# Two graph layers on eight cores: projection from a transposed input, earlier reloads, node gates in halves

### What is the reference?

```python
# x: (4096, 128) nodes, adj: (4096, 4096) zeros and ones; all float32
h = relu(layernorm(x))                       # over the 128 features
h = h @ W.T                                  # first layer: graph attention
scores = (h * attn_src).sum(-1)[None, :] + (h * attn_dst).sum(-1)[:, None]
s = where(scores > 0, scores, 0.2 * scores) * mask
e = exp(s - s.max(1)) * mask
x = x + elu((e / (e.sum(1) + 1e-8)) @ h)
h = relu(layernorm(x))                       # second layer, diagonals of adj taken out
node_support = adj_norm @ h
edge_output = gru_cell(node_support, h, edge weights)
edge_support = mean over 3 heads of gat_head(h, adj_norm, ...)
node_output = gru_cell(edge_support, h, node weights)
x = x + de * edge_output + dn * node_output  # de, dn: the diagonals of adj

def gru_cell(x, hstate, ...):
    r = sigmoid(ir + hr); z = sigmoid(iz + hz)
    n = tanh(inn + r * hn)
    return (1 - z) * n + z * hstate
```

### What does the change do?

The host also passes x transposed, in groups of 512 columns. TensorE centres a group by one product with the matrix (identity minus 1/128), ScalarE applies relu, and the scale by the inverse deviation moves behind the projection, into `keep`; `norm` and `turn` go. Statistics are taken in three batches (groups 0-1, 2-4, 5-7) instead of two. The four small weight loads go to ScalarE's DMA queue; the mask loads wait for group 6 of x instead of group 7. The layout of x, and of the stored features, is by group. Two of GpSimd's block clears stand among its mask loads. The first three feature reloads wait for their own score sums, not for all of them. The last divide, the products, the node gates and the mix run in two halves of 256 columns, and TensorE adds the two cells' parts while turning them; the output is scaled, added and stored in halves.

```diff
+    EDGES = (0, 2, 5, NG)
     F1 = F + 1
...
+        def at_r(b):
+            return bank[4 + b][:, 0:2 * P]
+        def at_z(b):
+            return bank[4 + b][:, 2 * P:4 * P]
+        def at_es(b):
+            return bank[2 + b][:, 0:2 * P]
+        def at_in(b):
+            return bank[(7, 1)[b]][:, 0:2 * P]
+        def at_turn(b):
+            return bank[(7, 0)[b]][:, 0:2 * P]
+        def at_y(k):
+            return bank[2 + k // 2][:, 2 * P + k % 2 * P:3 * P + k % 2 * P]
+        def side(b):
+            return slice(b * 2 * P, (b + 1) * 2 * P)
...
+            def rows8(c):
+                sp.dma_start(xg[:, :, :].rearrange("p (g k) f -> p g (k f)", g=2),
+                             x[2 * c:2 * c + 2].rearrange("g p k f -> p g (k f)")).then_inc(xg_in, 16)
+            for q in range(NG):
+                sp.dma_start(xts[:, q * CW:(q + 1) * CW], x_t[q]).then_inc(xt_in[q], 16)
+                sp.dma_start(xs[:, q * Q:(q + 1) * Q, :], x[q]).then_inc(x_in[q], 16)
...
+            def h1_back(k):
+                rows = slice(k * Q2, (k + 1) * Q2)
+                sp.dma_start(h1f[:, rows, :], h1_d[k]).then_inc(h1_in[k], 16)
+            sp.wait_ge(h1_stored, 16 * (C1 - 1))
+            for k in range(C1 - 1):
+                sp.wait_ge(part_summed, k + 1)
+                h1_back(k)
...
             sp.wait_ge(sums_done, 1)
-            for k in range(4):
-                rows = slice(k * Q2, (k + 1) * Q2)
-                sp.dma_start(h1f[:, rows, :], h1_d[:, rows, :]).then_inc(h1_in[k], 16)
-            sp.wait_ge(y_ready, 1)
-            sp.dma_start(out, y).then_inc(y_stored, 16)
-            sp.wait_ge(y_stored, 16)
+            h1_back(C1 - 1)
+            for b in range(2):
+                sp.wait_ge(y_ready, 2 * (b + 1))
+                sp.dma_start(out[:, 2 * b:2 * b + 2, :], y[:, 2 * b:2 * b + 2, :]).then_inc(y_stored, 16)
+            sp.wait_ge(y_stored, 32)
 
...
-            pool.wait_ge(x_in[NG - 1], 16)
+            pool.wait_ge(x_in[NG - 2], 16)
             for n in range(G1):
                 load_mask(n)
-            for n in range(G1, C1 * G1):
-                load_mask(n)
-
             whole = mask[:, :, :, :]
-            pool.wait_ge(const_ready, 4)
-            for c in range(C1):
+            def clear(c):
                 blocks = bass.AP(tensor=whole.tensor, offset=whole.offset + (c * T + c * Q2) * TB,
                                  ap=[whole.ap[0], [TB + P, Q2], [1, P]])
                 pool.wait_ge(w_done, (c + 1) * T)
                 pool.tensor_tensor(blocks, blocks, off[:, :].unsqueeze(1).to_broadcast([P, Q2, P]), ALU.mult,
                                    saturate=False)\
                     .then_inc(cleared, 1)
+            pool.wait_ge(const_ready, 4)
+            for n in range(G1, C1 * G1):
+                load_mask(n)
+                if n == 2 * G1 + 1:
+                    clear(0)
+                if n == 3 * G1 + 2:
+                    clear(1)
+            clear(2)
+            clear(3)
 
...
-            def norm(q):
-                act.wait_ge(norm_ready, 1 if q < FIRST else 2)
-                if q >= 2:
-                    act.wait_ge(turned, q - 1)
-                for k in range(2):
-                    t = q * Q + k
-                    act.activation(h0[:, q % 2, k, :], xs[:, t, :], ACT.Identity, bias=shift[:, t:t + 1],
-                                   scale=rstd[:, t:t + 1]).then_inc(h0_act, 1)
-
             def copy(q):
-                act.wait_ge(turned, q + 1)
+                act.wait_ge(centered, q + 1)
                 if q >= 2:
                     act.wait_ge(h_done, q - 1)
                 act.activation(h0t[:, q % 2, :], bank[q % 2], ACT.Relu).then_inc(h0t_ready, 1)
 
             def keep(q):
                 act.wait_ge(h_done, q + 1)
-                act.activation(hx[:, q * Q + 2:q * Q + 4, :], projected(q, 1), ACT.Copy).then_inc(kept_act, 1)
-
+                act.wait_ge(rstd_ready, batch_of(q) + 1)
+                for k in range(2):
+                    t = q * Q + 2 + k
+                    act.activation(hx[:, t, :], projected(q, 1)[:, k, :], ACT.Copy, scale=rstd[:, t:t + 1])\
+                        .then_inc(kept_act, 1)
+            act.dma_start(w0_s[:, :], w0).then_inc(w0_in, 16)
+            act.dma_start(att_s[:, 0:1], att_src.rearrange("a f -> f a")).then_inc(w0_in, 16)
+            act.dma_start(att_s[:, 1:2], att_dst.rearrange("a f -> f a")).then_inc(w0_in, 16)
+            act.dma_start(w0tu[:, 0:F], w0_t).then_inc(w0_in, 16)
+            copy(0)
             root(0)
-            norm(0)
-            for q in range(1, NG):
-                if q == FIRST:
-                    root(1)
-                norm(q)
-                copy(q - 1)
-                if q >= 2:
-                    keep(q - 2)
-            copy(NG - 1)
-            keep(NG - 2)
-            keep(NG - 1)
+            copy(1)
+            copy(2)
+            keep(0)
+            copy(3)
+            keep(1)
+            root(1)
+            copy(4)
+            keep(2)
+            copy(5)
+            keep(3)
+            root(2)
+            copy(6)
+            keep(4)
+            copy(7)
+            for q in range(5, NG):
+                keep(q)
...
-            keep_agg(H - 1)
-            act.wait_ge(es_done, 1)
-            act.activation(n_t, bank[2], ACT.Copy, scale=1.0 / H).then_inc(n_ready, 1)
+            for b in range(2):
+                act.wait_ge(agg_turned, H + b)
+                act.activation(agg_t[H - 1][:, side(b)], at_turn(b), ACT.Copy).then_inc(aggt_ready, 1)
+            for b in range(2):
+                act.wait_ge(es_done, b + 1)
+                act.activation(n_t[:, side(b)], at_es(b), ACT.Copy, scale=1.0 / H).then_inc(n_ready, 1)
 
             act.wait_ge(cell_ready, 1)
-            reset_update(1)
-            squash(1)
+            for b in range(2):
+                act.wait_ge(r_done, b + 2)
+                act.activation(rg[:, side(b)], at_r(b), ACT.Sigmoid, bias=brz[:, 1, 0:1]).then_inc(r_ready, 1)
+            for b in range(2):
+                act.wait_ge(i_read, b + 2)
+                act.activation(new[:, side(b)], new[:, side(b)], ACT.Tanh, bias=bi[:, 1, 2:3]).then_inc(t_ready, 1)
+                act.wait_ge(z_done, b + 2)
+                act.activation(zg[:, side(b)], at_z(b), ACT.Sigmoid, bias=brz[:, 1, 1:2]).then_inc(z_ready, 1)
 
...
             def scale(b):
                 v.wait_ge(root_ready, b + 1)
-                inverse(batch(b)).then_inc(norm_ready, 1)
-
-            def norm(q):
-                if q in (0, FIRST):
-                    v.wait_ge(norm_ready, 1 if q < FIRST else 2)
-                if q >= 2:
-                    v.wait_ge(turned, q - 1)
-                for k in range(2, Q):
-                    t = q * Q + k
-                    v.tensor_scalar(h0[:, q % 2, k, :], xs[:, t, :], mean[:, t:t + 1], rstd[:, t:t + 1],
-                                    ALU.subtract, ALU.mult).then_inc(h0_dve, 1)
+                inverse(batch(b)).then_inc(rstd_ready, 1)
 
             def keep(q):
                 v.wait_ge(h_done, q + 1)
-                v.tensor_copy(hx[:, q * Q:q * Q + 2, :], projected(q, 0)).then_inc(kept, 1)
+                v.wait_ge(rstd_ready, batch_of(q) + 1)
+                rows = slice(q * Q, q * Q + 2)
+                v.tensor_tensor(hx[:, rows, :], projected(q, 0),
+                                rstd[:, rows].unsqueeze(2).to_broadcast([P, 2, F + 3]), ALU.mult).then_inc(kept, 1)
 
             v.memset(ones3[:, :], 1.0).then_inc(const_ready, 1)
             v.memset(w0tu[:, F:F + 1], 0.0)
+            v.wait_ge(id_ready, 2)
+            v.tensor_scalar(cmat[:, :], ident[:, :], 1.0 / F, None, ALU.subtract).then_inc(center_ready, 1)
+            count(0)
             v.wait_ge(u_done, 1)
-            v.tensor_copy(w0tu[:, F + 1:F + 3], bank[6][:, 0:2]).then_inc(u_ready, 1)
-            for q in range(FIRST):
-                count(q)
+            v.tensor_copy(w0tu[:, F + 1:F + 3], bank[2][:, 0:2]).then_inc(u_ready, 1)
+            count(1)
             spread(0)
-            count(FIRST)
+            count(2)
             scale(0)
-            for q in range(2):
-                norm(q)
-            for q in range(FIRST + 1, NG):
-                count(q)
-                if q - FIRST - 1 == 1:
-                    norm(2)
+            count(3)
+            keep(0)
+            count(4)
             spread(1)
-            keep(0)
+            keep(1)
+            count(5)
             scale(1)
-            for q in range(3, NG):
-                norm(q)
-                keep(q - 2)
-            for q in range(NG - 2, NG):
+            keep(2)
+            count(6)
+            keep(3)
+            count(7)
+            spread(2)
+            keep(4)
+            scale(2)
+            for q in range(5, NG):
                 keep(q)
...
+            def divide_last():
+                a = acc2(H - 1)
```

(176 more changed lines are left out.)

51 lines of the change are left out of this document (22 added, 29 removed).

### Where does the old version spend its time?

How to read it: one execution, slowest core, us unless ns; L and a number is a source line. 1 busy time by engine, 2 the same in 40 slices (tenths; PEclk the granted TensorE clock), 3 DMA queues, 4 the chain that set the end, 5 groups by cost and what they waited for, 6 DMA issues and landing times.

```text
span 396.9 us, 8633 instructions; the slowest of 8 cores (391.7 to 396.9 us)
## 1 busy us (share of the span) xinstructions
PE 369.6 (93%) x3649; PEld 336.1 (85%) x3649; DVE 308.2 (78%) x524; ACT 286.0 (72%) x377; POOL 43.7 (11%) x53
## 2 busy tenths in 40 slices
PE   5899999999999999997999999999998999978981
PEld 5798999999999999997999999999455677867740
DVE  2957777677988777899876899874946999999815
ACT  1488767666788976884896778893543899999941
POOL 1501001111010100104002000002301000050000
PEclk9999999999999999999899999999999999999997
DMA  6999999999999999999999970030998000000000
GB/s 134 202 74 85 115 131 85 83 85 86 85 84 114 85 115 105 83 86 86 111 102 127 86 66 2 2 104 3 297 257 227 16 2 2 0 2 2 2 2 26
DMA packets 24631, 33.36 MB, mean 84 GB/s; under 512 B 3952, under 2 KB 13712, under 8 KB 24592
## 3 DMA queue, kind: packets, MB, share of 16 engines
q0 software_dynamic: 12864, 20.97, 57.7%
q1 hardware_dynamic: 11728, 11.83, 11.3%
HBM read 76.29 MB, written 2.38 MB: 198 GB/s over the span
## 4 chain that ended last, share of the span: by engine, by line
PE 60%; DVE 16%; ACT 13%; issue 5%; DMA 4%; SPq 1%; DVEq 0%; ACTq 0%
PE banks L1056 50%; ACT mask L568 8%; DVE w L785 4%; DMA mask<-h_d 2%; ACT mask L560 2%; DMA xs<-in_x 2%; PE banks L1037 2%; DVE mask L874 2%; DVE oe L732 2%; PE banks L976 1%; DVE full L868 1%; ACT rel L521 1%; PE banks L1174 1%; DVE stats L642 1%; PE banks L1024 1%
## 5 line engine op out<-in xcount | busy, mean ns | idle before, releaser
L1056 PE MATMUL banks<-hx,w 128*128 128x129 f32 x2048 | 232.8, 276 | 3.0 <-DVE w L785 2.8
L1056 PEld LDWEIGHTS banks<-hx,w 128*128 128x128 f32 x2048 | 231.3, 193 | 3.6 <-DVE w L785 3.2
L785 DVE SCALAR_TENSOR_TENSOR w<-rel,scal,mask 128x1024 f32<-128x1024 f32 x127 | 162.5, 1285 | 39.9 <-PE banks L1056 38.9
L521 ACT ACTIVATE rel<-rrow,scal 128x1024 f32<-128x1024 f32 x96 | 117.3, 1235 | 32.5 <-DVE w L785 32.2
L568 ACT ACTIVATE mask<-mask,kb 128x512 int16<-128x512 bf16 x84 | 53.8, 708 | 3.9 <-DVE mask L888 3.8
L1174 PEld LDWEIGHTS banks<-mask 128*128 128x128 bf16 x768 | 45.1, 97 | 12.9 <-issue 5.9
L1174 PE MATMUL banks<-mask 128*128 128x129 f16 x768 | 51.0, 220 | 4.6 <-ACT mask L568 3.6
L521 ACT ACTIVATE rel<-banks,scal 128x1024 f32<-128x1024 f32 x31 | 37.2, 1204 | 14.7 <-DVE w L785 14.7
L365 POOL DMA_DIRECT2D mask<-in_adj_b x32 | 23.0, 725 | 155.0 <-DMA mask<-in_adj_b 143.3
L888 DVE TENSOR_TENSOR mask<-m,est 128x2048 bf16<-128x2048 bf16 x23 | 29.1, 1263 | 0.0
L874 DVE TENSOR_TENSOR mask<-full,mask 128x512 f16<-128x512 f32 x24 | 17.6, 735 | 2.5 <-ACT mask L560 2.5
(11 more groups left out here) (214 smaller groups left out, 268.8 us busy)
## 6 DMA issues: line engine op xcount, KB each, us to landing
mask<-in_adj_b POOLq DMA_DIRECT2D x32, 512.0 KB, 53.6
m<-mask POOLq DMA_DIRECT2D x4, 1024.0 KB, 9.4
xs<-in_x SPq DMA_DIRECT2D x8, 256.0 KB, 6.9
xg<-in_x SPq DMA_DIRECT2D x4, 512.0 KB, 12.2
mask<-h_d SPq DMA_DIRECT2D x4, 512.0 KB, 9.4
rrow<-r_d SPq DMA_DIRECT2D x3, 512.0 KB, 12.1
h_d<-h SPq DMA_DIRECT2D x3, 512.0 KB, 10.7
h_d<-rel SPq DMA_DIRECT2D x1, 512.0 KB, 6.2
```

Source lines behind the costliest of these rows:

```text
L521: act.activation(rel[:, k % 2, :], rrow[:, c % 2, :] if c else wide, ACT.Relu, bias=nes[:, j:j + 1], scale=es2[:, j:j + 1]).then_inc(rel_d ...
L785: v.scalar_tensor_tensor(w[:, k % SLW, :], rel[:, k % 2, :], es[:, j:j + 1], mask[:, c, j, :], ALU.add, ALU.mult).then_inc(w_done, 1)
L1056: last = pe.matmul(acc[c % 2][it // PER][:, at:at + F1], w[:, k % SLW, it * P:(it + 1) * P], hx[:, j, 0:F1], start=j == 0 and it % PER == ...
```

### How long did it take before?

| what | value |
|---|---|
| median of 3 runs | 398.43 us (397.54 to 399.23) |
| profiled execution, its own time | 398.77 us |
| span of the slowest core (core 2) | 396.9 us, all cores 391.7 to 396.9 us |
| mean granted TensorE clock | 0.987 to 0.993 over the cores |
| TensorE busy | 369.6 us (93%) |
| VectorE busy | 308.2 us (78%) |
| ScalarE busy | 286.0 us (72%) |
| GpSimd busy | 43.7 us (11%) |
| moved by DMA | 33.36 MB; 134 and 202 GB/s in the first two of 40 slices of 9.92 us |
| share of the chain that ended last | L1056 50%, L568 8%, L785 4% |
| x loads (L287, L294) | 8 of 256 KB, median 6.9 us from issue to landing |
| feature reloads (L354) | 4 of 512 KB, median 9.4 us |

### What happened to the run time?

Change in run time: -2.4%.

The changed kernel takes 389.19 us (388.93 to 389.24, 4 runs) against 398.83 us (397.54 to 399.37, 4 runs): ratio 0.9762, 95% interval 0.9736 to 0.9787. It is faster by 9.6 us; the forecast was 390.6 us. One execution in what follows, 435.88 us with the clears put back, ran in a slower state at a granted clock of 0.86 on two cores, and no ratio counts it.

What follows compares the result with a forecast made beforehand. The prediction took TensorE's products to bound the middle, untouched, with gains in three serial stretches: 2.2 (head) + 0.4 (second attention's start) + 5.2 (tail) = 7.8 us off 398.4, so 390.6 us, between 387.5 and 394.5 us.

Steps and rivals of the forecast that it cites:

- The middle: Stretch between the kernel's start and its second attention: bound by TensorE's products (L1056), claimed not touched by the change.
- The head, 2.2 us: Start of the kernel, up to the last scaled copy: bound by loading 4.2 MB, ending at 27.8 us, 2.2 us earlier.
- The lead of the masks: Mask loads after x: they begin 6 us later, and being ahead of their use was claimed to bear it.
- The earlier reload: Start of the second attention: features reload issues some 2.6 us earlier; 0.4 us off, limited by TensorE's exponent sums.
- The tail, 5.2 us: Last 14.0 us of serial steps: halving and two additions moved to TensorE save 5.6 us, counted as 5.2.
- The way to a slower kernel: Input loading at the start: 4.2 MB at 134 GB/s takes 31 us, time about 402 us; chance of slower 0.03.

### Why was the prediction right, and which of its steps were wrong?

The forecast was 390.6 us, 7.8 us below the kernel before; the measured time was 389.2 us, 9.6 us below. In a second session the changed kernel was 8.5 us below (389.61 against 398.13). That the total came near is partly luck: the three terms of the sum, for the head, the reload and the tail, together came out some 2 us too large, and one part of the change that it took for neutral was worth a third of the gain.

The main causes of the measured gain are two. The tail in halves with TensorE adding the cells: from the last attention product to the end 17.2 us before and 12.4 us after. And the place of two of GpSimd's block clears: the kernel before with only those moved took 395.07 us against 398.13, 3.1 us. With the new tail and the earlier reload on top, and the old head kept, the kernel took 390.10 us, 5.0 us less again. The new head added 0.5 to 0.9 us at most, which is not clear of the noise: the executions of the changed kernel spread from 388.65 to 391.06 us.

- **The middle**, bound by TensorE's products and said to be not touched, was the step that failed outright. The change moves two clears from behind all mask loads to among them. Before, they ran back to back at 180.3 us, a VectorE operation of 0.42 us took 4.84 us beside them, and TensorE stood 2.53 us; on three of the eight cores, the slowest among them, the granted clock in the stretch from 180 to 210 us was 0.94, worth 1.8 us more. The two together are nearly all of the 4.5 us by which the loop of the first layer's products was longer there than with the clears apart (241.5 against 237.0 us). With only the clears moved they cost TensorE nothing: its waits for VectorE in that loop were 0.5 us in all. The row with the 4.84 us stands in the trace of the kernel before; the prediction read only its two ends.
- **The head, 2.2 us**, was too large in its net. The forecast had the last group of x landed near 22 us, at some 220 GB/s, and the last scaled copy ended at 27.8 us instead of 30.0. Loading was mis-sized: the trace shows 209 and 286 GB/s in the first two slices and the last group landed at 19.8 us (issued at 9.73, 10.1 us to landing). The work behind it took 5.7 us, as forecast (5.8), so the last copy ended at 25.5 us, not 27.8, and the head alone was 4.5 us shorter. The masks took that back.
- **The lead of the masks**, said to bear a start 6 us later, did not. They start 4.8 us later, VectorE waits 10.8 us in all for chunks between 28 and 70 us (once 4.3 us), and the loop of products is 241.0 us where it is 237.2 us with the new tail and the old head. 3.8 us lost against 3.6 us won on the first product leaves next to nothing on the slowest core. The kernel whose masks start at 12.75 us, and whose first product comes only at 53.3 us, has a loop of 237.3 us with all else of the change in place, so the lateness of the masks is behind the whole of that loss. It acts in two ways. Between 50 and 60 us TensorE made 75 products instead of 92, as VectorE waited for a chunk: some 1.8 us. And the second clear, which GpSimd issues only behind its 27th mask load, came 120 us into the loop instead of 112 with the old head; the VectorE operation beside it took 3.51 us instead of 1.28, and between 150 and 170 us TensorE made 167 products instead of 181: some 1.5 us.
- **The earlier reload** of the normalised features, put at 0.4 us, gave nothing. From the last score sum to the first attention product the cores take 11.7 to 12.6 us, whether the features come early or late; 11.8 is the common value before and after. VectorE's 1.07 us of waiting for the features went, and in its place VectorE waited 0.70 us for TensorE's exponent sums, which did not come sooner.
- **The tail, 5.2 us**, was right: 17.2 to 12.4 us is 4.8 on the slowest cores. The additions were put at 1.4 us for two whole tiles; with the halves kept and the sum back on VectorE the tail is 14.2 us, so they are 1.8 us of it and the halving the other 3.0. A part that the forecast had not named is the clock: in the old tail TensorE stood 4.42 us before its last four turns, the granted clock of the last 4.9 us was 0.51, the lower level of 1.2 GHz, and the turns took 0.96 us; in the new one it stayed at 1.00, and four such products took 0.61 us.
- **The way to a slower kernel**, the doubled input arriving at 134 GB/s, did not come about. It was near in another form: with the masks loaded beside x, from 12.75 us on, the kernel took 407.7 us.

Open stays in part why three variants of the changed kernel (clears back behind the mask loads, the old tail, the sum on VectorE with the halves kept; 394.49, 396.33 and 393.33 us) lost 2 us more than their own stage shows. The surplus is in their loops, 242.9 to 244.1 us. On the slowest core of each, VectorE waited no longer for masks in all than in the changed kernel (8.4 to 10.9 us against 11.7), but in longer pieces (up to 4.9, 5.0 and 6.3 us against 4.3); TensorE then stood 2.3 to 3.7 us at once instead of 1.6, and the granted clock fell to 0.83 for 10 us or 0.89 and 0.94 for 20 us, 1.7 us more, where it stayed at 1.00. Why the chunks came so stays open: on these cores the first mask load was issued no later (18.2 to 18.5 us against 18.7). That mask arrival varies from session to session would explain it, and was not shown.

### What carries over to other kernels?

When a faster start moves a bulk load later, price the load's lead chunk by chunk against its use, since the lead is spent before any engine shows it; and do not answer by starting it beside the input that the start itself waits for. Look over the whole timeline for single operations far above their usual length: here an operation of ten times its length named an engine pair that collided, and moving two instructions in the issue order gave a third of the gain. In a serial tail, halves pay where the steps alternate between engines, and sums that TensorE can make while it turns the data leave the row of the engine that is last.

### What did the hardware show that was not expected?

A VectorE operation on two tiles in SBUF did not merely slow down beside GpSimd's multiplication in place; it grew by about the whole of GpSimd's time: 4.84 us instead of 0.42 beside 3.98 us of GpSimd, 5.09 instead of 1.28 beside the same pair with the clears put back, and 3.40 instead of 1.28 beside one of 2.02 us. The Trainium skill, "SBUF — State Buffer", section "Who interferes with whom", says that a VectorE instruction with two SBUF inputs contends with a GpSimd instruction that reads SBUF. The traces agree: each excess (4.42, 3.81, 2.12 us) is about GpSimd's own time. The same section says that the issue order decides which of the two blocks. These rows do not show that order, as by their recorded starts VectorE began first, by 0.58, 0.02 and 0.29 us, and still waited; recorded spans of GpSimd are rough.

Two GpSimd instructions in a row can both be sat out: on six of the eight cores of the kernel before, one VectorE operation took about 4 us more than usual beside the pair. On the other two it got in between: it took 2.64 and 2.77 us instead of 1.28, GpSimd's pair 5.25 and 4.98 us instead of 3.98, and these two cores had the shortest loops of products of the eight, 238.6 and 238.8 us.

The DMA engines were busy for nine tenths or more of a slice at 83 GB/s while masks were loaded, and at 286 GB/s in the slice that held most of x. A transfer of 1.5 KB issued at 10.77 us, 2 us ahead of the first mask chunks, landed 33.5 us later; in the kernel before, where the first mask chunk was issued 6.4 us behind it, it took 6.9 us.
